# Adding a graph network's output in halves of 16-row chunks: 37 accumulating DMAs of 4 KB rows in place of 74 of 2 KB rows

## The chip, the cores and the metric

One core of a Trainium2 chip runs the kernel. The metric is the device time of one execution in microseconds. Engines are named as in the profile: PE is TensorE, DVE VectorE, ACT ScalarE, POOL GpSimd, SP SyncE, which only issues DMAs here.

## The reference

A graph with 100,000 nodes of 64 features and 25,000 edges (`src`, `dst`), in float32, passes through two layers, each added to its input.

```python
h = jnp.maximum(_layernorm(x), 0.0)
# attention over edges: rows = src, cols = dst, 4 heads of 16
q, k, v = h[rows] @ Wq, h[cols] @ Wk, h[cols] @ Wv
exp_att = exp(clip(einsum('ehd,ehd->eh', q, k), -10, 10))
att = exp_att / (segment_sum(exp_att, rows)[rows] + 1e-08)
x = x + segment_sum(att * v, rows)
h = jnp.maximum(_layernorm(x), 0.0)
# two SAGE layers, each: mean over a node's incoming edges of h[src]
h1 = relu(mean_by_dst(h[src]) @ W1l + b1 + h @ W1r)
x = x + mean_by_dst(h1[src]) @ W2l + b2 + h1 @ W2r
```

## The kernel before

The edges are 49 batches (`ROUNDS`) of 512, as 4 tiles of 128. The kernel has three stages over them, and GpSimd's indirect DMAs carry the edges' data in each.

In the first (b = 0 to 48) GpSimd gathers the rows of `x` for both ends of each edge and scatters attention sums into `att_sums` with an accumulating DMA; sums of edges with equal keys are formed on TensorE by a matrix of equalities. In the same time SP writes zeros into `att_sums` and `agg_sums`, and the bias `b2` (tile `b2all`) into those rows of `out` that are later added to. In the second stage GpSimd gathers from `att_sums` and scatters into `agg_sums`; beside it the nodes go through in 49 chunks of 2,048 rows (128 partitions of 16 rows; the last chunk has 1,696 rows on 106 partitions), and the new x is written to `x1_dram`.

The third stage is the one that the change touches most. The nodes go through in 98 units of 1,024 rows: 128 partitions of 8 rows (`R8`), 2 KB each. Unit 97, the last, has 672 rows on 84 partitions. For each unit s SP loads the rows of `x1_dram` into one of `NX` = 12 buffers (`load_x1(s)`, tile `xa`, line 390) and the aggregated sums into one of 4 `cat` buffers (`load_agg(s)`, line 395). VectorE normalises (`node_cat`, lines 636 to 657), TensorE transposes (1036) and multiplies (1054, 1067), ScalarE copies and applies relu (931, 925), and VectorE adds the result to x (`output(s)`, line 788), which counts `y_read`. On TensorE the second layer of a unit comes behind the transposes of the next one.

What happens to an output depends on s. The first `DIRECT` = 24 units are stored by SP into `out` as they are (`store_direct`). The next `KEPT` = 49 are kept in SBUF (tile `slots`, a view of `big`). The last 25 stay in `xa`. Meanwhile GpSimd gathers from `agg_sums` for the edges' part, and then scatters 49 batches of edge messages into `out` (`scatter_out`, line 463), each of 4 DMAs of 128 rows of 256 B. Only after all of these have landed does it add the kept and the last units to `out` by accumulating DMAs of 128 rows of 2 KB (`add`, line 550): one last unit, then two kept ones, and so on, 74 in all. A buffer `xa` of a last unit is free for unit s + 12 when its add has landed.

SP's own order in the third stage is, for iteration s: `store_direct(s - 1)`, `load_agg(s + 3)`, a load of a row of keys, and `load_x1(s + X_AHEAD)` with `X_AHEAD` = 8. A wait in one of them holds all that follow.

At the start SP loads `src` and `dst` (127 partitions of 196 values, and one last partition) into `src_key` and `dst_key`, lines 309 and 310, then ten small arrays, then writes the zeros. VectorE waits for all four key DMAs (line 586), GpSimd for what VectorE makes of them.

Of the kernel before, what the change touches and what calls it, by code (L numbers as in the profile page):

```python
# [7 lines left out]
P = 128  # L8
# [35 lines left out]
UNIT = P * R8  # L44
UNITS = N // UNIT
UTAIL = (N - UNITS * UNIT) // R8
DIRECT = 24
KEPT = ROUNDS
LAST = UNITS + 1 - DIRECT - KEPT
NX = 12  # L50
X_AHEAD = 8
# [3 lines left out]
assert UNITS * UNIT + UTAIL * R8 == N  # L55
# [6 lines left out]
def gnn_kernel(nc, x, src, dst, Wq, Wk, Wv, W1l, b1, W1r, W2l, b2, W2r, out):  # L62
# [5 lines left out]
    with ctx:  # L68
# [51 lines left out]
        unit_row = sb("unit_row", [P, UNITS + 1], i32)  # L120
# [136 lines left out]
        last_out = [sem(f"last_added{n}") for n in range(NX)]  # L257
# [39 lines left out]
        ALL = DIRECT + KEPT + LAST  # L297
# [5 lines left out]
        def _(sp):  # L303
            last = E - (P - 1) * COLS
            for key, given in ((src_key, src), (dst_key, dst)):
                flat = key[:].rearrange("p a b -> p (a b)")
                if key is src_key:
                    sp.wait_ge(s_fill, 2)
                sp.dma_start(flat[0:P - 1, :], given[0:(P - 1) * COLS].rearrange("(p c) -> p c", c=COLS)).then_inc(s_keys, 16)
                sp.dma_start(flat[P - 1:P, 0:last], given[(P - 1) * COLS:E].rearrange("(p c) -> p c", p=1)).then_inc(s_keys, 16)  # L310
# [31 lines left out]
            for c in range(ROUNDS):  # L342
# [4 lines left out]
                for u in range(begun, min(DIRECT + (UNITS + 1 - DIRECT) * (c + 1) // ROUNDS, UNITS + 1)):  # L347
                    sp.dma_start(unit_of(out, u), unit_rows(b2all, u)).then_inc(s_out, 16)
                    begun = u + 1
            assert begun == UNITS + 1  # L350
# [51 lines left out]
            def store_direct(s):  # L402
                sp.wait_ge(y_read, s + 1)
                sp.dma_start(unit_of(out, s), xa[s % NX].rearrange("p r d -> p (r d)")).then_inc(direct_out[s % NX], 16)
# [19 lines left out]
            sp.wait_ge(kept_out, 16 * KEPT)  # L424
            for n in range(NX):
                sp.wait_ge(last_out[n], 16 * len([s for s in range(DIRECT + KEPT, ALL) if s % NX == n]))
            sp.wait_ge(s_out, 16 * (UNITS + 2 - DIRECT))

        @block.gpsimd
        def _(pool):  # L430
# [10 lines left out]
            G_.iota(unit_row[:], pattern=[[P, UNITS + 1]], base=0, channel_multiplier=1).then_inc(s_mask, 1)  # L441
# [95 lines left out]
            pool.wait_ge(s_out, 16 * (UNITS + 2 - DIRECT))  # L537
# [17 lines left out]
            for f in range(LAST):  # L555
                s = DIRECT + KEPT + f
                pool.wait_ge(y_read, s + 1)
                after_waits()
                add(s, xa[s % NX].rearrange("p r d -> p (r d)"), last_out[s % NX])
                for t in range(2 * f, min(2 * f + 2, KEPT)):  # L560
                    add(DIRECT + t, slots[:, t, :], kept_out)

        @block.vector
        def _(dve):
# [243 lines left out]
            dve.wait_ge(s_out, 16 * (UNITS + 2 - DIRECT))  # L808
# [14 lines left out]
        def _(act):  # L823
# [20 lines left out]

            A.preload_act_table_set("natural_log_exp_and_others")
# [286 lines left out]
```

## Time and profile before

| | us |
|---|---|
| median of 3 runs | 2387.43 |
| lowest, highest | 2382.07, 2392.35 |
| profiled execution: its own time | 2397.01 |
| profiled execution: span from first to last instruction | 2395.3 |
| GpSimd busy in the span | 1863.8 (78%) |
| TensorE, VectorE, ScalarE busy | 1459.0, 1292.1, 812.4 |

The rows of the profile are from the one profiled execution, so sums made from them are compared with its own span and time. GpSimd's busy time is that of its DMA instructions, in which it writes the descriptors; the bytes are moved by 16 DMA engines, whose share the profile gives apart.

### The profile page before, as it was taken

Reading aid. Unit: us, or ns where it says so; the run is one execution under the profiler, and the core shown is the slowest. Engines: PE = TensorE matmul, PEld = TensorE weight load, DVE = VectorE, ACT = ScalarE, POOL = GpSimd, SP = SyncE. Lnnn points to the kernel's source line nnn. Section 1 sums busy time; section 2 is a strip of 40 time slices with the busy share of each in tenths; the row PEclk is TensorE's granted clock in tenths of the full one; section 3 lists DMA queues with packets and bytes.
Section 4 is the critical chain, followed back from the end, with each engine's and each line's share of the span. In section 5 each row is a group of like instructions: output and inputs, shape, how many; then the busy total and the mean of one; then the engine's idle time right before and its main releaser. Section 6 shows DMA issues by size and latency. Waiting matters only on the chain. (4 is left out here: it accounts for less than half of the span.)

```text
span 2395.3 us, 29186 instructions
## 1 busy us (share of the span) xinstructions
PE 1459.0 (61%) x8164; PEld 1137.2 (47%) x8164; DVE 1292.1 (54%) x5481; ACT 812.4 (34%) x2209; POOL 1863.8 (78%) x1462
## 2 busy tenths in 40 slices
PE   2466666666666653333333333379989889988783
PEld 1344444444444443232323232246767777777562
DVE  4365545655656636555555656447545444454662
ACT  2556552222222212222222222146434434344452
POOL 6778778777778776788888888777778877876787
PEclk9788777888888875555555555589989899999896
DMA  8944434544444536665656565456555455555799
GB/s 299 335 98 104 98 90 92 113 99 95 114 101 101 127 72 179 186 176 145 177 151 170 155 168 154 87 146 188 134 85 98 85 88 95 95 93 91 125 233 140
DMA packets 312680, 322.29 MB, mean 135 GB/s; under 512 B 210908, under 2 KB 215266, under 8 KB 312520
## 3 DMA queue, kind: packets, MB, share of 16 engines
q1 hardware_dynamic: 177560, 229.28, 29.1%
q0 software_dynamic: 120416, 65.25, 24.4%
q10 hardware_dynamic: 14544, 25.90, 3.6%
q8 instruction: 67, 1.10, 0.2%
q14 instruction: 93, 0.76, 0.1%
HBM read 175.46 MB, written 144.82 MB: 134 GB/s over the span
## 5 line engine op out<-in xcount | busy, mean ns | idle before, releaser
L957 PE MATMUL bank<-h_e,same 128*128 128x64 f32 x1960 | 350.7, 358 | 436.8 <-DVE same L620 434.6
L957 PEld LDWEIGHTS bank<-h_e,same 128*128 128x128 f32 x1960 | 338.8, 270 | 444.8 <-ACT h_e L912 442.4
L452 POOL DMA_INDIRECT got<-in_x,x_rows x352 | 342.7, 974 | 116.2 <-issue 100.9
L463 POOL DMA_INDIRECT out<-sums,dst_row x196 | 318.9, 1627 | 96.9 <-issue 96.3
L463 POOL DMA_INDIRECT agg_sums<-sums,dst_row x196 | 330.6, 1687 | 77.0 <-issue 59.8
L463 POOL DMA_INDIRECT att_sums<-sums,sum_row x196 | 313.8, 1601 | 69.4 <-issue 58.7
L1054 PE MATMUL bank<-catT,w 128*128 128x512 f32 x490 | 265.5, 625 | 58.8 <-ACT catT L931 58.8
L1067 PEld LDWEIGHTS bank<-w2r,gT 128*128 128x128 f32 x1568 | 213.5, 199 | 93.3 <-issue 81.9
L452 POOL DMA_INDIRECT got<-att_sums,src_key x196 | 200.8, 1025 | 62.1 <-issue 49.7
L452 POOL DMA_INDIRECT big<-agg_sums,src_key x196 | 196.5, 1003 | 65.0 <-issue 59.2
L657 DVE SCALAR_TENSOR_TENSOR area<-work,rstd 128x512 f32<-128x512 f32 x98 | 68.0, 694 | 318.9 <-issue 283.5
L931 ACT COPY catT<-bank 128x512 f32<-128x512 f32 x245 | 142.5, 581 | 263.0 <-PE bank L1036 260.9
L999 PE MATMUL bank<-big 128*128 128x391 bf16 x392 | 153.3, 391 | 127.6 <-DVE big L708 124.8
L1067 PE MATMUL bank<-w2r,gT 128*128 128x64 f32 x1568 | 207.5, 277 | 0.0
L843 ACT COPY sums<-bank 128x256 f32<-128x256 f32 (+1 forms) x147 | 55.3, 376 | 436.1 <-PE bank L957 323.1
L620 DVE SCALAR_TENSOR_TENSOR same<-key_row,keys_f,upto 128x128 f32<-128x128 f32 (+3 forms) x392 | 193.0, 547 | 8.0 <-DMA key_row<-key_dram 8.0
L925 ACT ACTIVATE gT<-bank,b1c 128x512 f32<-128x512 f32 x245 | 168.7, 689 | 59.7 <-PE bank L1054 55.0
L636 DVE BATCH_NORM_STATS2 stats<-got 128x6 f32<-128x64 f32 x352 | 48.8, 211 | 249.7 <-DMA got<-in_x,x_rows 249.7
L957 PE MATMUL bank<-vals,same 128*128 128x68 f32 x980 | 140.3, 307 | 65.5 <-DVE vals L676 65.4
L985 PE MATMUL bank<-big 128*128 128x392 bf16 x392 | 104.6, 446 | 109.8 <-ACT big L874 80.8
L957 PEld LDWEIGHTS bank<-vals,same 128*128 128x128 f32 x980 | 133.1, 219 | 75.3 <-DVE vals L676 75.2
L1036 PE MATMUL bank<-ident,area 128*128 128x128 f32 x784 | 125.2, 285 | 57.3 <-DMA area<-agg_sums 31.2
(133 smaller groups left out, 2700.3 us busy)
## 6 DMA issues: line engine op xcount, KB each, us to landing
att_sums<-work SPq DMA_DIRECT2D x49, 552.5 KB
area<-att_sums SPq DMA_DIRECT2D x48, 544.0 KB, 4.8
agg_sums<-work SPq DMA_DIRECT2D x49, 520.0 KB, 3.0
key_row<-key_dram ACTq DMA_DIRECT2D x98, 256.0 KB, 4.7
area<-x_dram SPq DMA_DIRECT2D x97, 256.0 KB, 4.4
area<-agg_sums SPq DMA_DIRECT2D x97, 256.0 KB, 4.6
area<-in_x SPq DMA_DIRECT2D x48, 512.0 KB, 3.6
x_dram<-area SPq DMA_DIRECT2D x48, 512.0 KB, 2.7
```

The lines of the kernel that those rows point to most:

```text
L452: pool.indirect_dma_start(out=to, out_offset=None, in_=table, in_offset=bass.IndirectOffsetOnAxis(ap=row, axis=0)).then_inc(s, 16)
L463: pool.indirect_dma_start(out=table, out_offset=bass.IndirectOffsetOnAxis(ap=row_of(j), axis=0), in_=values[:, j, :], in_offset=None, comp ...
L620: ins = V.scalar_tensor_tensor(out=same[b % 2][:, pieces(j):pieces(j + 1)], in0=key_row[b % 2][:, 0:w], scalar=keys_f[:, b, j:j + 1], in1= ...
L657: return V.scalar_tensor_tensor(out=to, in0=of, scalar=0.0, in1=bcast(rstd[:, 0:n], D), op0=ALU.max, op1=ALU.mult)
L925: A.activation(gT[g % 2][:], G[g % 2], ACT.Relu, bias=b1c[:, 0:1]).then_inc(g_ready, 1)
L931: A.copy(catT[g % 2][:], CATT[:, g % 2, :]).then_inc(catT_copied, 1)
L957: ins = T.matmul(to[:, i * width:(i + 1) * width], same[b % 2][:, pieces(j) + i * P:pieces(j) + (i + 1) * P], values[:, j, :], start=(j == ...
L985: ins = T.matmul(HIST[:, h, 0:HI + 1], low[i % 2][:, t, h * P:(h + 1) * P], high[i % 2][:, t, :], start=(c == 0), stop=(c == COLS - 1))
L999: T.matmul(HIST[:, c % 2, 0:HI], one, hist_hi[:, h, :], start=(h == 0), stop=False)
L1036: ins = T.transpose(CATT[:, g % 2, t * P:(t + 1) * P], of(t), ident[:])
L1054: T.matmul(G[g % 2], w1[:], catT[g % 2][:], start=True, stop=True).then_inc(g_done, 1)
L1067: ins = T.matmul(to[:, o:o + D], gT[g % 2][:, t * P:(t + 1) * P], w2r[:], start=not direct, stop=not direct or (q == 1 and t == 3))
```

## The change

Units become halves of the 16-row chunks: unit u is 8 of the 16 rows of each partition of chunk u // 2, so a unit's rows are 2 KB pieces 4 KB apart in DRAM. There are 98 units as before, but units 96 and 97 now have 106 partitions each. 24 are stored directly, 48 kept, 26 last. Two neighbours lie side by side in SBUF (in `slots` or in `xa`) and are added to `out` by one DMA of 128 rows of 4 KB. The order of the adds is four kept pairs, one last pair, then two kept pairs and a last one in turn until the 24 kept pairs are used up, then last pairs alone: 37 adds. `X_AHEAD` is 4. The semaphores `last_added` are one for each pair of buffers. At the start the two DMAs of `src` stay on SP and wait for one fill, and those of `dst` are issued by ScalarE ahead of its table load.

```diff
-UNITS = N // UNIT
+UNITS = 2 * (FULL + 1)
 DIRECT = 24
-KEPT = ROUNDS
-LAST = UNITS + 1 - DIRECT - KEPT
+KEPT = ROUNDS - 1
+LAST = UNITS - DIRECT - KEPT
 NX = 12
-X_AHEAD = 8
+X_AHEAD = 4
...
         def unit_of(t, u):
-            if u == UNITS:
-                return t[UNITS * UNIT:N, :].rearrange("(p r) w -> p (r w)", r=R8)
-            return t[u * UNIT:(u + 1) * UNIT, :].rearrange("(p r) w -> p (r w)", r=R8)
+            chunk = chunk_of(t)[0][u // 2] if u // 2 < FULL else chunk_of(t)[1]
+            return chunk[:, u % 2 * R8 * D:(u % 2 + 1) * R8 * D]
 
         def unit_rows(tile, u):
-            return tile[0:UTAIL if u == UNITS else P]
+            return tile[0:P if u // 2 < FULL else TAIL]
...
-            for key, given in ((src_key, src), (dst_key, dst)):
-                flat = key[:].rearrange("p a b -> p (a b)")
-                if key is src_key:
-                    sp.wait_ge(s_fill, 2)
-                sp.dma_start(flat[0:P - 1, :], given[0:(P - 1) * COLS].rearrange("(p c) -> p c", c=COLS)).then_inc(s_keys, 16)
-                sp.dma_start(flat[P - 1:P, 0:last], given[(P - 1) * COLS:E].rearrange("(p c) -> p c", p=1)).then_inc(s_keys, 16)
+            flat = src_key[:].rearrange("p a b -> p (a b)")
+            sp.wait_ge(s_fill, 1)
+            sp.dma_start(flat[0:P - 1, :], src[0:(P - 1) * COLS].rearrange("(p c) -> p c", c=COLS)).then_inc(s_keys, 16)
+            sp.dma_start(flat[P - 1:P, 0:last], src[(P - 1) * COLS:E].rearrange("(p c) -> p c", p=1)).then_inc(s_keys, 16)
...
-                        sp.wait_ge(last_out[s % NX], 16 * ((s - NX - DIRECT - KEPT) // NX + 1))
+                        sp.wait_ge(last_out[s % NX // 2], 16 * ((s - NX - DIRECT - KEPT) // NX + 1))
...
-            out8 = out.rearrange("(n r) w -> n (r w)", r=R8)
+            out16 = out.rearrange("(n r) w -> n (r w)", r=ROWS)
 
-            def add(u, of, s):
-                pool.indirect_dma_start(out=out8, out_offset=bass.IndirectOffsetOnAxis(ap=unit_row[:, u:u + 1], axis=0),
+            def add(c, of, s):
+                pool.indirect_dma_start(out=out16, out_offset=bass.IndirectOffsetOnAxis(ap=chunk_row[:, c:c + 1], axis=0),
                                         in_=of, in_offset=None, compute_op=ALU.add).then_inc(s, 16)
...
-            for f in range(LAST):
-                s = DIRECT + KEPT + f
-                pool.wait_ge(y_read, s + 1)
+            pool.wait_ge(y_read, DIRECT + KEPT)
+            kept = 0
+            for f in range(LAST // 2):
+                for t in range(kept, min(KEPT // 2, 4 + 2 * f)):
+                    add(DIRECT // 2 + t, slots[:, 2 * t:2 * t + 2, :].rearrange("p t w -> p (t w)"), kept_out)
+                    kept = t + 1
+                s = DIRECT + KEPT + 2 * f
+                pool.wait_ge(y_read, s + 2)
                 after_waits()
-                add(s, xa[s % NX].rearrange("p r d -> p (r d)"), last_out[s % NX])
-                for t in range(2 * f, min(2 * f + 2, KEPT)):
-                    add(DIRECT + t, slots[:, t, :], kept_out)
+                n = s % NX
+                add(s // 2, area[:, n * HALF:(n + 2) * HALF], last_out[n // 2])
...
+            last = E - (P - 1) * COLS
+            flat = dst_key[:].rearrange("p a b -> p (a b)")
+            act.wait_ge(s_fill, 2)
+            A.dma_start(flat[0:P - 1, :], dst[0:(P - 1) * COLS].rearrange("(p c) -> p c", c=COLS)).then_inc(s_keys, 16)
+            A.dma_start(flat[P - 1:P, 0:last], dst[(P - 1) * COLS:E].rearrange("(p c) -> p c", p=1)).then_inc(s_keys, 16)
             A.preload_act_table_set("natural_log_exp_and_others")
```

## Rows read from the trace of the kernel before

**Rows 1.** The page: busy time of the engines, and two strips of 40 slices

```profile
PE 1459.0 (61%) x8164; PEld 1137.2 (47%) x8164; DVE 1292.1 (54%) x5481; ACT 812.4 (34%) x2209; POOL 1863.8 (78%) x1462
...
POOL 6778778777778776788888888777778877876787
...
DMA  8944434544444536665656565456555455555799
```

**Rows 2.** GpSimd's waits: for what, us in total, times, longest

```profile
POOL got L452 <- issue: 150.6, 494, 0.3
```

**Rows 3.** Order of time, first 15 us: start, us, engine, instruction [idle before]

```profile
3.23 4.44 SPq L310 DMA_DIRECT2D dst_key<-in_dst  x1
...
12.57 0.36 DVE L586 TENSOR_SCALAR x_rows<-src_key 128x196 int32<-128x196 int32 x1 [9.25 <-DMA dst_key<-in_dst]
...
14.14 1.27 POOL L452 DMA_INDIRECT got<-in_x,x_rows  x1 [9.20 <-DVE x_rows L586]
```

**Rows 4.** Groups of GpSimd's instructions: count, busy us, mean ns, idle before

```profile
L463 POOL DMA_INDIRECT out<-sums,dst_row x196 | 318.9, 1627 | 96.9 <-issue 96.3 <-DMA out<-sums,dst_row 0.6
...
L550 POOL DMA_INDIRECT out<-big,unit_row x49 | 77.7, 1585 | 14.9 <-issue 14.6 <-DVE area L788 0.3
```

**Rows 5.** The chain that ended last, on the page, by line

```profile
POOL out L550 4%; POOL out L463 0%; POOLq L68 0%; POOLq L449 0%
```

**Rows 6.** Order of time on GpSimd: first two and last two adds

```profile
2248.23 1.90 POOL L550 DMA_INDIRECT out<-area,unit_row  x1 [2.38 <-issue]
2250.44 1.55 POOL L550 DMA_INDIRECT out<-big,unit_row  x1 [0.30 <-issue]
...
2384.38 1.55 POOL L550 DMA_INDIRECT out<-area,unit_row  x1 [0.30 <-issue]
2386.24 1.55 POOL L550 DMA_INDIRECT out<-big,unit_row  x1 [0.31 <-issue]
```

**Rows 7.** Order of time on VectorE: outputs of units 72, 73, 79, 80, 97

```profile
2219.27 0.69 DVE L788 TENSOR_TENSOR big<-area,bank 128x512 f32<-128x512 f32 x1 [0.52 <-PE bank L1067]
...
2223.55 0.69 DVE L788 TENSOR_TENSOR area<-area,bank 128x512 f32<-128x512 f32 x1 [0.52 <-PE bank L1067]
...
2249.23 0.69 DVE L788 TENSOR_TENSOR area<-area,bank 128x512 f32<-128x512 f32 x1 [0.52 <-PE bank L1067]
...
2267.44 0.69 DVE L788 TENSOR_TENSOR area<-area,bank 128x512 f32<-128x512 f32 x1 [1.93 <-PE bank L1067]
...
2356.27 0.69 DVE L788 TENSOR_TENSOR area<-area,bank 128x512 f32<-128x512 f32 x1 [2.11 <-PE bank L1067]
```

**Rows 8.** SP's queue: longest wait from 2225 us, and the load behind it

```profile
SPq L390 <- DMA out<-area,unit_row: 22.5, 1, 22.5
...
2253.77 0.52 SPq L395 DMA_DIRECT2D area<-agg_sums  x1
```

**Rows 9.** Busy us (instructions) by stretch, then granted clock, DMA share, GB/s

```profile
2260.00:2340.00 80.00, 65.08 (x389) 49.64 (x389) 47.80 (x209) 40.75 (x84) 67.20 (x43) 0.95 1.13 231
2362.00:2386.00 24.00, 0.00 (x0) 0.00 (x0) 0.00 (x0) 0.00 (x0) 20.20 (x13) 0.50 1.04 141
```

**Rows 10.** DMA issues from 2246 to 2356 us: KB, median us to landing

```profile
area<-agg_sums SPq DMA_DIRECT2D x16, 256.0 KB, 8.8
area<-x_dram SPq DMA_DIRECT2D x12, 256.0 KB, 5.8
```

**Rows 11.** First chunk's sums, issue and use; the line's median on the page

```profile
899.82 1.11 SPq L363 DMA_DIRECT2D area<-att_sums  x3
...
914.77 0.19 DVE L750 TENSOR_SCALAR zn<-area 128x64 f32<-128x64 f32 x1 [3.34 <-DMA area<-att_sums]
...
area<-att_sums SPq DMA_DIRECT2D x48, 544.0 KB, 4.8
```

**Rows 12.** Two early stretches, columns as in rows 9

```profile
20.00:80.00 60.00, 27.74 (x130) 18.28 (x131) 28.89 (x142) 30.36 (x85) 45.66 (x48) 0.84 1.03 383
2.00:9.00 7.00, 0.00 (x0) 0.00 (x0) 1.14 (x2) 0.11 (x1) 2.89 (x9) 1.00 0.07 20
```

More of the change, by code:

```diff
@@ L43 @@
 R8 = 8
-UNIT = P * R8
-UNITS = N // UNIT
-UTAIL = (N - UNITS * UNIT) // R8
+UNITS = 2 * (FULL + 1)
 DIRECT = 24
-KEPT = ROUNDS
-LAST = UNITS + 1 - DIRECT - KEPT
+KEPT = ROUNDS - 1
+LAST = UNITS - DIRECT - KEPT
 NX = 12
-X_AHEAD = 8
+X_AHEAD = 4
 AHEAD = 30
 EDGE_FROM = DIRECT - 3
-assert UNITS * UNIT + UTAIL * R8 == N
+assert DIRECT % 2 == KEPT % 2 == LAST % 2 == NX % 2 == 0
 def pieces(j):
@@ L119, in gnn_kernel @@
         lane = sb("lane", [P, 2])
-        unit_row = sb("unit_row", [P, UNITS + 1], i32)
+        chunk_row = sb("chunk_row", [P, FULL + 1], i32)
         cnt = sb("cnt", [P, ROUNDS, TILES])
@@ L256, in gnn_kernel @@
         kept_out = sem("kept_added")
-        last_out = [sem(f"last_added{n}") for n in range(NX)]
+        last_out = [sem(f"last_added{n}") for n in range(NX // 2)]
         def chunk_of(t):
@@ L295, in key_row_of @@
             return flat.rearrange("(a n) -> a n", a=1).broadcast_to([P, TILES * P])
-        ALL = DIRECT + KEPT + LAST
+        ALL = UNITS
         SAGE, OUT = ROUNDS, 2 * ROUNDS
@@ L346, in _ @@
                     load_lo_row(c - FIND_FROM + 1)
-                for u in range(begun, min(DIRECT + (UNITS + 1 - DIRECT) * (c + 1) // ROUNDS, UNITS + 1)):
+                for u in range(begun, DIRECT + (UNITS - DIRECT) * (c + 1) // ROUNDS):
                     sp.dma_start(unit_of(out, u), unit_rows(b2all, u)).then_inc(s_out, 16)
                     begun = u + 1
-            assert begun == UNITS + 1
+            assert begun == UNITS
             x_chunks, x_t = chunk_of(x)
@@ L403, in store_direct @@
                 sp.wait_ge(y_read, s + 1)
-                sp.dma_start(unit_of(out, s), xa[s % NX].rearrange("p r d -> p (r d)")).then_inc(direct_out[s % NX], 16)
+                sp.dma_start(unit_of(out, s), unit_rows(xa[s % NX], s).rearrange("p r d -> p (r d)")).then_inc(direct_out[s % NX], 16)
             for s in range(X_AHEAD):
@@ L423, in _ @@
                     load_x1(s + X_AHEAD)
[L424 to L427, printed above, removed]
+            sp.wait_ge(kept_out, 16 * KEPT // 2)
+            for n in range(NX // 2):
+                sp.wait_ge(last_out[n], 16 * len([s for s in range(DIRECT + KEPT, ALL) if s % NX == 2 * n]))
+            sp.wait_ge(s_out, 16 * (UNITS + 1 - DIRECT))
         @block.gpsimd
@@ L440, in _ @@
             G_.iota(lane_i[:], pattern=[[P, 2]], base=0, channel_multiplier=1).then_inc(s_mask, 1)
-            G_.iota(unit_row[:], pattern=[[P, UNITS + 1]], base=0, channel_multiplier=1).then_inc(s_mask, 1)
+            G_.iota(chunk_row[:], pattern=[[P, FULL + 1]], base=0, channel_multiplier=1).then_inc(s_mask, 1)
             pool.wait_ge(s_plain, 2)
@@ L536, in _ @@
                 pool.wait_ge(direct_out[n], 16 * len(range(n, DIRECT, NX)))
-            pool.wait_ge(s_out, 16 * (UNITS + 2 - DIRECT))
+            pool.wait_ge(s_out, 16 * (UNITS + 1 - DIRECT))
             for i in range(ROUNDS):
@@ L554, in _ @@
             pool.wait_ge(scattered, 64 * (OUT + ROUNDS))
-            for f in range(LAST):
-                s = DIRECT + KEPT + f
-                pool.wait_ge(y_read, s + 1)
+            pool.wait_ge(y_read, DIRECT + KEPT)
[6 more added lines that the diff above has]
+                pool.wait_ge(y_read, s + 2)
                 after_waits()
-                add(s, xa[s % NX].rearrange("p r d -> p (r d)"), last_out[s % NX])
-                for t in range(2 * f, min(2 * f + 2, KEPT)):
-                    add(DIRECT + t, slots[:, t, :], kept_out)
+                n = s % NX
+                add(s // 2, area[:, n * HALF:(n + 2) * HALF], last_out[n // 2])
+            assert kept == KEPT // 2
         @block.vector
@@ L807, in _ @@
             dve.wait_ge(s_z1, 16 * ROUNDS)
-            dve.wait_ge(s_out, 16 * (UNITS + 2 - DIRECT))
+            dve.wait_ge(s_out, 16 * (UNITS + 1 - DIRECT))
             node_cat(0)
```

## The prediction

> **What bounds the kernel now.** I read the page first for busy shares and for the strips over the span, then the end of the chain of waits, then GpSimd's own waits, then the order of time around the last 150 us and the first 15 us. GpSimd (POOL) is busy 78% of the span, more than any other engine, and its strip shows 6 to 8 tenths in every slice; the DMA strip stands at 9 only in the first slices and the last two [rows 1]. The missing fifth is no slack: 494 of the gaps before the gathers into `got` are 0.3 us of issue each [rows 2]. So GpSimd runs from its first gather at 14.14 us to the end, one indirect DMA behind the other. Its longest gap of another kind, 9.20 us, is at the start, before that first gather [rows 3].
>
> The price of one indirect DMA on GpSimd does not follow its bytes: a scatter into `out` of 128 rows of 256 B takes 1627 ns, an add of 128 rows of 2 KB takes 1585 [rows 4]. The chain that ended last consists of the adds of line 550 for 4% of the span [rows 5]: 74 adds, the first at 2248.23, the last at 2386.24, one each 1.86 us and hardly a gap [rows 6]. The end of the span, 2395.3, is 9.1 us after that last start. Compute has ended by then: the last output unit is added at 2356.27 [rows 7].
>
> Two more things are to be seen in the tail. Units come 4.28 us apart while nothing holds them (2219.27 to 2223.55), then unit 79 is at 2249.23 and unit 80 only at 2267.44 [rows 7]: SP stood 22.5 us in `load_x1` of unit 85, which wants the add of unit 73, and the sums of unit 81 are queued behind it and leave at 2253.77 [rows 8]. And the DMA engines are no longer idle: from 2260 to 2340 they move 231 GB/s at a share of 1.13, and with the adds alone from 2362 to 2386 141 GB/s at 1.04 [rows 9]. 141 GB/s is just 256 KB in 1.86 us, GpSimd's pace; what the engines could do with adds alone isn't to be seen.
>
> **The change part by part.**
>
> *37 adds of 512 KB for 74 of 256 KB.* (24 kept pairs, 13 of the last 26 units.) On GpSimd an add stays at 1.86 us with its gap, since between 256 B and 2 KB rows the price didn't rise [rows 4]; the other bound is twice that, if rows of 4 KB are made of two pieces. I take 1.86. GpSimd then needs 37 x 1.86 = 69 us where it needed 138. If that set the end, 69 us would go. It won't: the bytes are the same, and compute lies in the way.
>
> *DMA.* What has to move after 2248.2: 37 adds of 512 KB (19.4 million bytes) and both loads of the units from 84 to 97 (12 x 512 KB and 2 x 424 KB, 7.2 million), 26.6 million bytes in all. At the 231 GB/s of the mixed stretch that is 115 us. Lower bound of the price of one add: 1.86 us, DMA no limit; upper bound: twice the old one, 3.72 us, if an engine pays by byte at the pace seen. The mixed rate lies between (512 KB at 231 GB/s is 2.3 us), and is what these very engines did with adds and loads together; I take it.
>
> *Order and four ahead.* The first four adds are kept pairs, the fifth frees xa of units 72 and 73. Before, SP's wait for an add began eight units ahead of the compute; now `load_x1(84)` waits in iteration 80, so that the sums up to unit 83 are already loaded. Outputs run at 4.28 us to unit 82 (2249.23 + 3 x 4.28 = 2262) instead of to 79. Behind SP's wait then stand `load_agg(84)` and all later loads. The fifth add starts at 2255.7 and lands at about 2263 to 2267, so a stall of 10 to 20 us remains, three units later than before. Four units ahead are 17 us; a load of x1 lands in 5.8 us under adds [rows 10]: hidden. GpSimd's new wait for 72 outputs is met at 2219.27 at the latest, when output 72, the 73rd, is made [rows 7], and the first pairs' waits as well: nothing.
>
> *Compute.* From output 83 at the earliest (2264 + 5.8 + 8.8 for both loads [rows 10], less their overlap, + 4.9 as between the sums' landing and output 80 before: about 2277) fourteen units of 4.28 us end at 2337.
>
> *The last two units.* They are now halves of the last chunk, 106 partitions, where one unit of 84 was. The trace has loads of this shape: the sums of the first chunk, 450.5 KB on 106 partitions, issued at 899.82, are awaited until 914.77, 14.9 us, where the same line's 544 KB on 128 partitions land in 4.8 [rows 11]. That is 30 GB/s. Units 96 and 97 want 4 x 212 KB = 868 kB, so 28 us at that rate. Five units of compute (21 us) hide most; about 8 us show, by this lower price. Upper bound: packets under adds. One unit's 72 packets per engine land in 8.8 us, 0.12 us each; at two engines 954 packets would be 115 us.
> The Trainium skill, "DMA: Bandwidth & Descriptors", section "Why a DMA increments its semaphore by 16 and not by 1", says that such a copy uses the largest number of engines up to 16 that divides its outer dimension: 2 for 106, 14 for 84. This trace agrees, with its 14.9 against 4.8 us. By that rule this step costs what I have put in; with 16 engines the sum would be 8 us less.
>
> *Key arrays by two queues.* Before, four DMAs on SP; the second row DMA of `dst` takes 4.44 us to issue, and the first use of the keys is at 12.57 [rows 3]. From 2 to 9 us the engines move 20 GB/s at a share of 0.07, about one sixteenth: one engine carries both arrays; the zeroing that follows moves 383 GB/s over sixteen, 24 each [rows 12]. 199 kB at some 23 GB/s are 8.7 us, all of the wait. If the ACT queue's copy takes another engine, both arrays are there 4.3 us sooner, and as GpSimd has no slack until 2248 all of it reaches the end. If it is the same engine, nothing changes, and the weights and zeros that SP now issues some 5 us sooner may lie between its packets, up to 3 us late. The only row of this shape shows both arrays on one engine, so I take 0, bounds -4.3 and +3.
> The skill's same section says that the engines used on these queues are the lowest-numbered ones, whichever of the two queues issues; by it the sum is this 0 too, by separate engines it would be 4.3 us less. No run here shows which engines they are.
>
> *The rest.* Units' rows are the same 2 KB, now every 4 KB in DRAM: loads, direct stores and the 74 fills of `out`, as many as before. No row prices the pitch; they run beside GpSimd's unbroken chain of gathers and scatters, and I put 0, with 2 us either way.
>
> *Sum, on the profiled execution.* 2248.2 + 115 (bytes) + 8 (two-engine loads) + 7 (what is left of the last add's 9.1 once its own 2.3 are in the 115) = 2378, against 2395.3: 17 us less. That execution took 2397.0, the median of the three timed is 2387.4; the difference is applied to the median: **2370 us**.
>
> **The rivals.** 0.5% is 12 us, about what a measurement of this kernel can tell from no change.
>
> *A: DMA engines set the pace (forecast), 2370, own range 2358 to 2382.* For it: shares over 1 in the tail; against: landing times of adds and loads were steady, so there was room at 231.
>
> *B: compute paces.* A 4 KB row costs little more than one of 2 KB, and adds keep up. Output 97 at 2337 + 8 for the two-engine loads, + 9.1 for the add: 2354, 41 us less, so 2346. For it: the fixed part of a packet is paid half as often. Against: a share of 1.04 with only 141 GB/s.
>
> *C: nothing is won.* An add of 512 KB takes 3.72 us, on GpSimd or on the engines: 2248.2 + 36 x 3.72 + 9.1 = 2391, 4 us less: 2383. For it: same bytes, and 1.04 with adds alone.
>
> *D: slower, by the loads of units 96 and 97 on two engines behind queued adds.* If half of their 954 packets cost 0.12 us and the rest 0.033 (a key packet at 23 GB/s), it is 73 us and not 28: 2378 + 45 = 2423, 28 more than before: 2415. It decides from an average of 0.047 us a packet on (45 us), where the gain of 17 is used up.
>
> *E: the key copies run on two engines:* A less 4, 2366.
>
> **How the numbers follow.** A 0.42, B 0.15, C 0.23, D 0.13, E 0.04, other 0.03. The likeliest gives 2370. The range reaches from 2345, which leaves out half of B, to 2396, which leaves out D. Faster than 2375.5: B, E and most of A, 0.55; slower than 2399.4: D and part of the rest, 0.16; between: 0.29.
>
> **What would show it.** First add still near 2248; 37 of them near 1.55 us of GpSimd each, with waits between them on outputs; a combined rate of 220 to 250 GB/s until near the end; the outputs stalled once, after unit 82; loads of units 96 and 97 landing 10 us or more late with TensorE idle before them; first gather still at 14 us. I am wrong towards B if the adds land in 7 us throughout, towards C if GpSimd's add grows or the adds land after 20 us and more, towards D if the last two sums' loads take 30 us each.

## The result

The kernel after takes 2402.41 us (median of six, 2399.18 to 2404.73), the kernel before 2389.83 (six, 2382.07 to 2392.35): a ratio of 1.0057, 95% interval 1.0041 to 1.0073. The change makes it slower by 0.6%. The forecast was 2370, with a range up to 2396.

The profiled execution of after took 2404.1 us with a span of 2402.4. The page, as in [rows 1]:

```profile
PE 1462.3 (61%) x8164; PEld 1144.5 (48%) x8164; DVE 1295.3 (54%) x5481; ACT 812.3 (34%) x2209; POOL 1794.2 (75%) x1425
...
POOL 6778777777777766788888888777788777876731
...
DMA  8844444544444536665656666367455555555894
```

GpSimd is busy 69.6 us less, 37 adds fewer; its strip ends in 3 and 1 and that of DMA in a 4, where both were full before. So the end has gained idle time and no speed. Then GpSimd's two groups of adds (columns as in [rows 4]), then its first two adds, the one with the longest wait, and the last.

```profile
L545 POOL DMA_INDIRECT out<-big,chunk_row x24 | 38.9, 1622 | 9.4 <-issue 9.4
...
L545 POOL DMA_INDIRECT out<-area,chunk_row x13 | 20.4, 1569 | 81.7 <-DVE area L788 80.2 <-issue 1.5
```

```profile
2245.32 1.55 POOL L545 DMA_INDIRECT out<-big,chunk_row  x1 [2.38 <-issue]
2247.18 1.55 POOL L545 DMA_INDIRECT out<-big,chunk_row  x1 [0.30 <-issue]
...
2299.78 1.55 POOL L545 DMA_INDIRECT out<-area,chunk_row  x1 [18.77 <-DVE area L788]
...
2391.83 1.55 POOL L545 DMA_INDIRECT out<-area,chunk_row  x1 [10.71 <-DVE area L788]
```

An add costs GpSimd what it did, 1.55 us and a 0.30 gap, and there are 37 of them. The time that this frees has turned into waiting: 80.2 us for outputs of VectorE, where the 49 adds of [rows 4] waited 0.3 us for them. The first add starts 2.9 us earlier than in [rows 6], the last 5.6 us later. From the first add to the end of the span it is 157.1 us, against 147.1 before; I use this stretch below, since it leaves out how early the adds start, which varies (see before_again).

The outputs on VectorE of units 79 to 83, 96 and 97, to be held against [rows 7]:

```profile
2245.04 0.69 DVE L788 TENSOR_TENSOR area<-area,bank 128x512 f32<-128x512 f32 x1 [0.52 <-PE bank L1072]
2249.33 0.69 DVE L788 TENSOR_TENSOR area<-area,bank 128x512 f32<-128x512 f32 x1 [0.53 <-PE bank L1072]
2253.61 0.69 DVE L788 TENSOR_TENSOR area<-area,bank 128x512 f32<-128x512 f32 x1 [0.53 <-PE bank L1072]
2274.68 0.68 DVE L788 TENSOR_TENSOR area<-area,bank 128x512 f32<-128x512 f32 x1
2298.29 0.69 DVE L788 TENSOR_TENSOR area<-area,bank 128x512 f32<-128x512 f32 x1 [0.76 <-PE bank L1072]
...
2387.55 0.69 DVE L788 TENSOR_TENSOR area<-area,bank 128x512 f32<-128x512 f32 x1 [8.78 <-PE bank L1072]
2390.34 0.69 DVE L788 TENSOR_TENSOR area<-area,bank 128x512 f32<-128x512 f32 x1 [2.11 <-PE bank L1072]
```

Unit 80 now comes at 2249.33 and not at 2267.44: the stall has moved, as forecast. But units 82 and 83 take 21.1 and 23.6 us where a free unit takes 4.3. Over the 17 units from 80 to 97 the outputs are 68 us later than 4.29 us each would make them: 42 at units 82 to 84, 14 at 91, 13 at 95 and 96. The last output is at 2390.34, 34 us later than in [rows 7], and now it holds the last add.

The stretches say the same, columns as in [rows 9]:

```profile
2262.00:2300.00 38.00, 7.00 (x28) 5.38 (x28) 7.34 (x32) 4.51 (x10) 16.23 (x11) 0.55 1.07 215
2300.00:2340.00 40.00, 32.76 (x196) 25.40 (x196) 25.49 (x112) 20.62 (x42) 19.29 (x12) 0.88 1.09 234
2340.00:2366.00 26.00, 20.09 (x112) 15.42 (x112) 14.38 (x64) 11.77 (x24) 6.50 (x4) 0.79 0.82 167
2366.00:2400.00 34.00, 13.78 (x74) 10.54 (x74) 5.23 (x19) 6.08 (x11) 3.10 (x2) 0.73 0.31 58
```

In the first two stretches the engines do move 215 to 234 GB/s, the forecast's rate. In the first 38 us TensorE works for 7. In the last 34 the engines are at a share of 0.31: the bytes have been moved early, and what is left waits for compute.

The chain that ended last, in order of time (start, us, what), and SP's queue in the stall (columns as in [rows 8]), show who holds whom:

```profile
2252.75 9.44 DMA out<-area,chunk_row
2262.21 9.37 DMA area<-x_dram
2271.61 1.12 DVE stats L636 x8
2274.77 16.49 issue
2291.26 1.09 PE bank L1041 x4
...
2334.17 11.24 issue
...
2350.99 24.00 DMA area<-x_dram
```

```profile
2262.21 0.32 SPq L385 DMA_DIRECT2D area<-x_dram  x1
2262.57 1.33 SPq L390 DMA_DIRECT2D area<-agg_sums  x1
2263.95 4.19 SPq L385 DMA_DIRECT2D area<-x_dram  x1
2268.18 3.64 SPq L390 DMA_DIRECT2D area<-agg_sums  x1
2271.86 18.99 SPq L385 DMA_DIRECT2D area<-x_dram  x1
```

The add of units 72 and 73 lands at 2262.2, SP issues the rows and the sums of unit 84 at once, the rows are there after 9.4 us, but the sums only when TensorE starts again at 2291.3, 29 us after their issue. SP itself stands 18.99 us in one issue in that time; that its queue was full and took no more is my reading, and not shown.

At the start nothing has moved. Window from 2 to 9 us, and first use of the keys and first gather, against [rows 12] and [rows 3]:

```profile
2.00:9.00 7.00, 0.00 (x0) 0.00 (x0) 1.14 (x2) 1.28 (x1) 2.84 (x9) 1.00 0.18 44
```

```profile
13.02 0.36 DVE L586 TENSOR_SCALAR x_rows<-src_key 128x196 int32<-128x196 int32 x1 [9.71 <-DMA dst_key<-in_dst]
...
14.59 1.28 POOL L447 DMA_INDIRECT got<-in_x,x_rows  x1 [9.70 <-DVE x_rows L586]
```

### The profile page after: what moved, and what is told of

It reads as the page before. It is cut to its first block and busy times, and to the rows that moved or that the text cites. A ratio compares the mean times of both kernels' runs of the same rounds, so it can differ in the third digit from the quotient of the medians.

```text
span 2402.4 us, 29134 instructions
## 1 busy us (share of the span) xinstructions
PE 1462.3 (61%) x8164; PEld 1144.5 (48%) x8164; DVE 1295.3 (54%) x5481; ACT 812.3 (34%) x2209; POOL 1794.2 (75%) x1425
## 5 line engine op out<-in xcount | busy, mean ns | idle before, releaser
L458 POOL DMA_INDIRECT agg_sums<-sums,dst_row x196 | 323.8, 1652 | 79.9 <-issue 60.5
```

Source lines behind the costliest of these rows:

```text
L458: pool.indirect_dma_start(out=table, out_offset=bass.IndirectOffsetOnAxis(ap=row_of(j), axis=0), in_=values[:, j, :], in_offset=None, comp ...
```

## The experiments

**Theory T:** a DMA engine serves its queues by turns of packets, not by bytes. A packet is here what the profile counts as one: a 4 KB row of an add, a 2 KB row or a 256 B piece of a load. With adds of 4 KB rows queued without a gap, each packet of a load waits for a 4 KB packet, and the 64 packets of 256 B in a unit's sums cost as much as 64 rows of the adds. **Rival S:** the 106-partition units at the end, on two engines. **Rival K:** the key arrays' new queues delay what follows. **Rival O:** the order, with kept pairs first.

The packets from 2274 to 2296 us of after, by queue (q0 carries GpSimd's DMAs, q1 SP's; packets, MB, share of 16 engines), are the row on which T rests:

```profile
q0 software_dynamic: 1151, 4.19, 95.4%
q1 hardware_dynamic: 1151, 0.52, 12.3%
```

1151 and 1151, while the bytes stand 8 to 1 and the engines' time 95.4% to 12.3%: neither bytes nor time are shared equally, the counts are. 1151 over 16 engines are 72 packets each, one unit (64 of sums, 8 of rows; the counts also hold one packet more for each DMA and engine, as the 5184 packets of the 36 adds from 2246 to 2390 us show: 9 per engine and add), in 22 us: 0.306 us for a pair of packets. 72 such pairs are a unit's 22 to 24 us. The Trainium skill, "DMA: Bandwidth & Descriptors", section "Queues, rings and completion order", says that an engine goes round between the queues that have work, packet by packet, where a packet holds several descriptors. The equal counts agree with going round, if a turn holds as many of the profile's packets on either queue; how many it holds isn't shown here. Before, from 2262 to 2300, the same two rows are

```profile
q0 software_dynamic: 2899, 5.27, 77.1%
q1 hardware_dynamic: 7691, 3.51, 34.6%
```

2.65 load packets to one add packet. The median times from issue to landing of the adds from 2270 to 2290 us, before and then after, show where a backlog stood:

```profile
out<-big,unit_row POOLq DMA_INDIRECT x7, 7.0
```

```profile
out<-big,chunk_row POOLq DMA_INDIRECT x4, 19.8
```

Before, the adds land in 7 us from the first on, so the engines keep up with GpSimd's one add each 1.86 us, and the loads had turns without a row of an add beside them. In after the time grows, from 8.5 us for the kept adds up to 2258 to these 19.8.

All runs, with medians beside the kernel before on the same chip; the last column is from one profile of each, first add to end of span:

| version | us | ratio to before, 95% | first add to end |
|---|---|---|---|
| before | 2389.83 | | 147.1 |
| before_again | 2389.55 | 0.9994 (0.9979 to 1.0010) | 145.3 |
| after | 2402.41 | 1.0057 (1.0041 to 1.0073) | 157.1 |
| keys_alone | 2390.33 | 1.0003 (0.9988 to 1.0019) | 146.4 |
| tail_first | 2394.16 | 1.0023 (1.0004 to 1.0042) | 144.1 |
| sums_aside | 2400.56 | 1.0034 (1.0012 to 1.0057) | 151.6 |
| pairs_first | 2402.55 | 1.0050 (1.0032 to 1.0068) | 152.2 |
| two_kb | 2414.16 | 1.0104 (1.0077 to 1.0131) | 167.8 |
| rings | 2404.06 | 1.0076 (1.0051 to 1.0101) | 161.7 |
| paced2 | 2414.40 | 1.0108 (1.0080 to 1.0135) | 167.9 |
| staged_tail | 2387.28 | 1.0003 (0.9987 to 1.0019) | 133.2 |
| two_kb_tail | 2394.34 | 1.0039 (1.0023 to 1.0055) | 146.5 |
| tail_pairs | 2389.59 | 1.0016 (0.9999 to 1.0033) | 139.9 |
| rings_tail_pairs | 2386.33 | 0.9994 (0.9975 to 1.0012) | 134.9 |
| ahead_eight | 2417.62 | 1.0135 (1.0109 to 1.0160) | 166.7 |
| paced2_tail | 2402.36 | 1.0061 (1.0039 to 1.0082) | 146.2 |
| paced3_tail | 2398.42 | 1.0052 (1.0029 to 1.0075) | 141.2 |
| staged_pairs | 2382.14 | 0.9963 (0.9942 to 0.9984) | 125.1 |

### keys_alone: the kernel before with the keys by two queues

Its edit is the hunk of the change at `src_key` and `dst_key`, and nothing else.

> The kernel before, with only the copies of the key arrays changed (src on SP, dst on ACT). If both queues' copies run on the same DMA engine, the first gather stays at 14 to 15 us and the time within 2 us of before. If they run on two engines, first gather near 10 us and 4 us less.

Measured: 2390.33 us, ratio 1.0003. The keys are first used at 12.85 us (12.57 before). Rival K is out. From 2 to 9 us it shows a share of 0.18 and 45 GB/s, more than the 0.07 and 20 of [rows 12], because SP now issues the weights from 2.02 us on and the first zeros at 8.54. The keys are no earlier, which fits one engine for both queues; which engines they ran on isn't shown.

### tail_first: the 106-partition chunk as units 0 and 1

```diff
-            chunk = chunk_of(t)[0][u // 2] if u // 2 < FULL else chunk_of(t)[1]
+            chunk = chunk_of(t)[0][u // 2 - 1] if u > 1 else chunk_of(t)[1]
...
-            return tile[0:P if u // 2 < FULL else TAIL]
+            return tile[0:P if u > 1 else TAIL]
```

> The changed kernel, with the 106-row chunk as units 0 and 1 in place of 96 and 97. If the last two units' loads on two engines cost what the trace of after shows between outputs 94 and 97 (13 us more than at 4.28 us a unit), 13 us less than after: 2389. If that wait only covers another one (the adds still queued), less than 3 us.

Measured: 2394.16 us (2389 expected), and 144.1 us from the first add to the end, 13.0 less than after. Output 97 comes at 2379.79, and the last four units keep their 4.29 us. So S is part of the cause, 13 us of the tail; the stall at units 82 to 84 is untouched by it. The stretch is now below before's 147.1, and the ratio 1.0023 in place of 1.0057: against before, the change is slower mostly by this shape.

### sums_aside: sums of units 84 to 95 loaded as 2 KB packets into an idle tile

```diff
+                if 84 <= s < 96:
+                    sp.dma_start(got[s % NB][:], unit_of(agg_sums, s)).then_inc(agg_in[s % NB], 16)
+                    return
```

> The changed kernel, but the sums of units 84 to 95 are loaded with the same bytes as 128 packets of 2 KB into an unused tile (the computation then takes old sums for these units), in place of 1024 packets of 256 B. Theory 1, a DMA engine takes one packet of each queue in turn, so that each of 72 packets of a unit waits for a 4 KB row of an add: now 16 packets wait, the stalls before outputs 82 to 84 and 91 shrink from 56 us to 15 or 20, time near 2365. Theory 2, the engines' bytes are the limit (215 GB/s, nearly all adds): stalls as before, 2400 within 4 us.

The kernel leaves out bringing these sums to where they are used, so its output is wrong. Measured: the same bytes in 16 packets per engine and unit, and the stalls behind output 82 are gone; the 21.0 us before output 82 are there as in after, so they don't come from these sums. Outputs on VectorE from unit 82 on:

```profile
2278.65 0.68 DVE L791 TENSOR_TENSOR area<-area,bank 128x512 f32<-128x512 f32 x1
2285.10 0.68 DVE L791 TENSOR_TENSOR area<-area,bank 128x512 f32<-128x512 f32 x1
2291.47 0.68 DVE L791 TENSOR_TENSOR area<-area,bank 128x512 f32<-128x512 f32 x1
2298.08 0.68 DVE L791 TENSOR_TENSOR area<-area,bank 128x512 f32<-128x512 f32 x1
```

6.4 us a unit, up to unit 93: 16 turns of 0.4 us. The two queues have equal counts here too, 2236 packets of adds and 2233 of loads from 2280 to 2330 us. With after's 23.6 us for 72 turns this is the clearest support of T: bytes and adds are equal in the two, only the number of load packets and the tile that they go to differ. But every unit now pays 2 us over 4.29, so that outputs 82 to 93 are 40 us late in all where after's are 56, not the 15 to 20 expected. And the time, 2400.56 where 2365 was expected, hardly fell, because the two-engine loads of units 96 and 97 now met queued adds (SP stood 26.88 us in one issue at 2339.79).

### pairs_first: last pairs ahead of the kept ones

```diff
-                for t in range(kept, min(KEPT // 2, 4 + 2 * f)):
+                for t in range(kept, (0 if f < 4 else 2 * (f - 3) if f < LAST // 2 - 1 else KEPT // 2)):
```

> The changed kernel with another order of the 37 adds: the first four last pairs at once, then two kept pairs before each further last pair, the rest of the kept pairs before the final one. Theory 1 with the burst of kept adds as its cause: xa buffers come free 7 us after the first add and loads of units 84 to 91 meet fewer queued adds; 20 to 30 us less than after, 2375 to 2382. Theory 2: bytes as before, at most 5 us less. If a single add between the loads is enough to starve them, within 5 us of after as well.

Measured: 2402.55 us, as after. Outputs 82 and 83 came at 2266.18 and 2285.43, relative to the first add 13.0 and 17.3 us sooner than in after, and output 97 at 2378.97; but ten adds were issued only after output 95, at 2365.83. By itself the order gains 5 us of the stretch (152.2) and nothing in the median that can be told, where 20 to 30 us were expected: the stalls of 19.2 us before output 83 and 20.6 before 90 show that a backlog without the burst of kept adds holds a load as well.

### two_kb: each pair added by two DMAs of 2 KB rows

```diff
-                pool.indirect_dma_start(out=out16, out_offset=bass.IndirectOffsetOnAxis(ap=chunk_row[:, c:c + 1], axis=0),
-                                        in_=of, in_offset=None, compute_op=ALU.add).then_inc(s, 16)
+                for h in range(2):
+                    pool.indirect_dma_start(out=out8, out_offset=bass.IndirectOffsetOnAxis(ap=chunk_row[:, 2 * c + h:2 * c + h + 1], axis=0),
+                                            in_=of[:, h * R8 * D:(h + 1) * R8 * D], in_offset=None, compute_op=ALU.add).then_inc(s, 16)
```

> The changed kernel with its halves, order and four ahead, but each pair added by two DMAs of 128 rows of 2 KB, 74 in all. Theory 1, the merged rows are what costs: GpSimd hands over one row of 2 KB per engine and 0.23 us again, the adds never queue, the loads land in 6 to 9 us, and the end is set by GpSimd as before: 147 us from the first add to the end, 2390. Rival, the 106-row units, the order or the halves cost it: 2399 or more.

Measured: 2414.16 us. The stall after unit 82 is gone, some 5.9 us a unit up to 93, and the queues from 2262 to 2300 are again at 2 to 1:

```profile
q0 software_dynamic: 2809, 5.10, 82.2%
q1 hardware_dynamic: 5594, 2.57, 26.7%
```

Then 35 us pass between outputs 94 and 95, with SP in the issue of the rows of unit 97:

```profile
2355.76 0.68 DVE L789 TENSOR_TENSOR area<-area,bank 128x512 f32<-128x512 f32 x1
2390.73 0.68 DVE L789 TENSOR_TENSOR area<-area,bank 128x512 f32<-128x512 f32 x1
```

```profile
2341.24 29.75 SPq L385 DMA_DIRECT2D area<-x_dram  x1
```

The expectation of 2390 missed because it priced these loads as in after. From the issue of unit 96's rows (2340.36) to the first transposes of unit 97 (2393.71) it is 53.3 us for 954 packets on each of two engines, 0.056 us a packet; in after, where five adds were issued from 2341 to 2381, the same is 2346.53 to 2380.99, 34.5 us, 0.036 a packet. This is the forecast's rival D, met in another version.

### rings: half of each unit's sums by the ACT queue

```diff
+                u = s + NB
+                if TWO <= u < ALL:
+                    A.dma_start(unit_rows(cat[u % NB], u)[:, R8 // 2:R8, 0, :],
+                                unit_of(agg_sums, u).rearrange("p (r d) -> p r d", d=D)[:, R8 // 2:R8]).then_inc(agg_half[u % NB], 16)
```

`TWO` is 84, and SP's own load is of the first half of the rows from there on.

> The changed kernel, where from unit 84 on half of each unit's sums is loaded by the ACT queue. Theory 1, an engine takes one packet from each queue in turn: a unit's loads need 40 turns of 0.33 us and not 72, so a stalled unit takes 14 us in place of 24, and the time falls by 8 to 15 us, to 2390. Rival, a queue of loads gets a share of bytes or of time, however many packets: within 4 us of after.

Measured: outputs at 2272.08, 2286.36, 2300.07 and 2314.16, 14.1 us each, as T has it for 40 turns and not 72. From 2286 to 2300 three queues take part:

```profile
q0 software_dynamic: 698, 2.53, 90.6%
q1 hardware_dynamic: 699, 0.40, 13.2%
q10 hardware_dynamic: 536, 0.13, 4.4%
```

698 and 699 again. The time did not fall by the 8 to 15 us expected (2404.06, and a stretch 4.6 us longer than after's): the stalls were shorter but more (units 82 to 85), and 20 us went at units 91 to 93, while SP stood 18.01 us in the issue of unit 97's rows.

### paced2: never more than two adds under way

```diff
+                if len(landed) >= IN_FLIGHT:
+                    pool.wait_ge(*landed[-IN_FLIGHT])
```

> The changed kernel, but GpSimd starts an add only when the add two before has landed. Theory 1: fewer rows are queued on an engine, gaps let the loads of 256 B through, the stalls before outputs 82 to 84 shrink from 42 us to 20 or less; adds go at some 3 us each, 111 us in all: 2385 to 2395. Rival, the depth of the adds' queue does not matter since one queued row is enough to hold a packet of a load: within 4 us of after, or slower by the adds' lower rate.

Measured: 2414.40 us, past the expected 2385 to 2395. Outputs 6 us apart from unit 82 to 93, so it is the backlog and not the 4 KB row as such that stalls the loads. The adds, 4.1 us apart (35 intervals from 2246.02 to 2389.68) and not 3, then lay over the loads of units 96 and 97, as in two_kb.

### staged_tail: 106 partitions first, sums by 2 KB rows and a ScalarE copy

The edit of tail_first, and from unit 84 (`STAGED`) on the sums go to `got` and from there to `cat`:

```diff
+                if s >= STAGED:
+                    if s >= STAGED + NB:
+                        sp.wait_ge(agg_copied, s - STAGED - NB + 1)
+                    sp.dma_start(unit_rows(got[s % NB], s), unit_of(agg_sums, s)).then_inc(agg_in[s % NB], 16)
+                    return
...
+                u = s + 1
+                if STAGED <= u < ALL:
+                    act.wait_ge(agg_in[u % NB], 16 * (u // NB + 1))
+                    A.copy(cat[u % NB][:, :, 0, :], got[u % NB][:].rearrange("p (r d) -> p r d", d=D)).then_inc(agg_copied, 1)
```

> The changed kernel with the 106-row chunk first, and the sums of units 84 to 97 loaded as 2 KB rows into an idle tile and copied into place by ScalarE. Theory 1: 16 turns of 0.4 us a unit, so outputs every 6.4 us while adds are queued, none at 24; output 97 near 2372 if the first add is at 2247, end 10 us later: 2384, 6 us less than the kernel before. Rival, the engines' total of bytes sets the end: no better than the same kernel without the copies, 2394.

Measured: 2387.28 us, ratio 1.0003. With S removed and the packets of T fewer, the stretch is 133.2 us, 24 less than after.

### two_kb_tail, tail_pairs, rings_tail_pairs, ahead_eight

The first three put edits above together; ahead_eight is after with `X_AHEAD = 8`.

> Both changes at once: each pair is added by two DMAs of 2 KB rows (74 in all), and the chunk of 106 partitions is made the first two units. If the 35 us between outputs 94 and 95 of the version with 2 KB rows alone came from the two-engine loads of units 96 and 97 behind queued adds, they are gone: outputs keep some 5.5 us a unit from 83 to the end, output 97 comes at 2360 to 2370, and the time falls from 2414 by about 30 us, to 2375 to 2390, the kernel before or better. If the many adds themselves held that version, it stays above 2400.

Measured: 2394.34 us; outputs keep their pace to unit 97, which comes 113.4 us after the first add (155.9 in two_kb), and the stretch is that of before, since GpSimd again issues 74 adds of 1.86 us: 146.5 us. The shape at the end cost two_kb 21 us of the stretch. The expected 2375 to 2390 was missed. Set against tail_first, this is the merge by itself, with layout, order and lookahead the same: 144.1 us and 1.0023 with 37 adds, 146.5 us and 1.0039 with 74. Merging neither wins nor loses anything clear: what GpSimd saves goes into the stalls of T.

> The kernel after, with the chunk of 106 partitions as the first two units and the pairs of the last units added ahead of the kept ones (two kept per pair from the fifth on, the rest before the final one). Rows stay 4 KB. If a load's packets each wait for one packet of an add, the stalls shrink only where no kept add is queued: output 97 at some 2365, against 2379.8 with the chunk first alone and 2379.0 with the pairs first alone. The end is then set by the engines that add what is left, 2380 to 2388. If order and shape don't add up, it is 2394 as with the chunk first alone.

Measured: 2389.59 us, against 2380 to 2388 expected, stretch 139.9. Output 97 at 2364.27, as expected, and still two stalls of some 20 us, before outputs 83 and 90. Order and shape add up: 5 and 13 us, 17 in all.

> As the version with the chunk of 106 partitions first and the last units' pairs first, and half of each unit's sums from unit 84 come by the ACT queue, so that the two queues' packets are taken in turn and a unit's 72 packets per engine wait for some 40 add packets and not 72. Output 97 at 2360 or before, end 2375 to 2385. If the second queue takes its turns from the row loads and not from the adds, no difference from the version without it.

Measured: 2386.33 us, just past the range of 2375 to 2385, stretch 134.9; 5 us less than without the second queue.

> The kernel after with the row loads eight units ahead of the compute in place of four, and nothing else. SP's wait for the first pair then comes four units earlier, in front of the sums of units 80 to 83: the outputs stand still from output 79 on and not from 82. If the outputs' stalls set the end, up to three units' time (13 us) is lost: 2405 to 2417. If the engines' bytes set it, the time is the same, 2402, or less by what the earlier row loads gain.

Measured: 2417.62 us, 15 more than after (19 by the ratios, 10 in the stretch). The stall comes before output 79, and is one of 49 us (2242.78, then 2291.91). So of the parts of the change "four units ahead" is a help, of 10 to 19 us.

### paced2_tail, paced3_tail, staged_pairs, before_again

> The kernel after with never more than two adds under way (GpSimd waits until the add before the last has landed) and the chunk of 106 partitions as the first two units. If backlog and the two-engine loads are the whole cause, outputs keep some 6 us a unit from 82 to 97 (to about 2363), 37 adds at some 3 us end 111 to 120 us after the first, and the run ends 125 to 132 us after the first add, 15 to 20 us less than the 147 of the kernel before: 2372 to 2382. If the adds' own landing with only two under way holds it, the end is past 140 us and the time that of the kernel before or more.

Measured: 2402.36 us, stretch 146.2: the second of its alternatives. Outputs came 6.3 us apart to unit 95, but an add waits for the one before the last, and with two under way they are 3.77 us apart (36 intervals from 2254.27 to 2389.93). Its last add, at 2389.93, still waited 2.05 us for the landing of one before it.

> As the version with two adds under way and the chunk of 106 partitions first, with three under way. If a short backlog already costs the loads their turns, outputs come more slowly (8 to 10 us a unit where kept adds are queued) and the end is later than with two; if the engines stand idle between adds with two, this one is 3 to 8 us faster: 2368 to 2380.

Measured: 2398.42 us, stretch 141.2. Outputs 83 to 88 are 9.7 us apart, in the expected 8 to 10: three under way are already a backlog. The time missed its range of 2368 to 2380. With two or three under way, pacing trades one wait for the other, and gives no gain.

> The kernel after with the chunk of 106 partitions first, the pairs of the last units ahead of the kept ones, and the sums of units 84 to 97 loaded as 2 KB rows into an idle tile and copied to their place by ScalarE, so that a unit's loads are 16 packets per engine and not 72. If packet counts decide, the stalls of 19 and 20 us before outputs 83 and 90 of the version without the copies are gone, all outputs are there by 2355 relative to a first add at 2248, and the end is 125 to 133 us after the first add (133 with the kept pairs first): 2372 to 2385.

Measured: 2382.14 us, ratio 0.9963, 95% interval 0.9942 to 0.9984: the only version faster than both kernels, by 0.4% than before and by 0.9% than after (0.9963 over 1.0057). The stretch is 125.1 us. Two windows of it, one with adds and loads, one with adds alone, and its last two adds:

```profile
2262.00:2340.00 78.00, 65.28 (x386) 49.69 (x385) 50.26 (x223) 45.78 (x95) 36.85 (x23) 0.93 1.06 248
2358.00:2375.00 17.00, 0.00 (x0) 0.00 (x0) 0.00 (x0) 0.00 (x0) 7.38 (x5) 0.50 1.07 210
```

```profile
2363.18 1.55 POOL L551 DMA_INDIRECT out<-big,chunk_row  x1 [0.30 <-issue]
2365.04 1.55 POOL L551 DMA_INDIRECT out<-area,chunk_row  x1 [0.30 <-issue]
```

GpSimd has issued everything by 2366.6, and the engines work off the rest, at 210 GB/s up to 2375. Here they are what bounds the tail, as the forecast had it for after. Their busy share is 1.07 at 210 GB/s here and 1.04 at 141 in [rows 9]: a share over 1 stands for no one rate in bytes, and the prediction's argument from it was weak.

> The kernel before, unchanged, with a profile of its own. The time is that of the kernel before within 0.2%. The first add, at 2248.2 in the profile shown, may come anywhere from 2237 to 2255, as in the profiles of the changed versions; what comes after it, 147.1 us, should be the same within 2 us, since GpSimd issues 74 adds with no gap. If that stretch varies by 5 us or more as well, single profiles can't tell versions 10 us apart.

Measured: 2389.55 us, ratio 0.9994, first add at 2242.12, stretch 145.3, 1.8 us less than in the first profile. So before's stretch, which GpSimd's pace sets, repeats to about 2 us, and the start of the adds to about 6. How well the other stretches repeat, no second profile shows.

## Why the prediction was wrong

*Right:* an add of 4 KB rows costs GpSimd 1.86 us with its gap; the first add stays near 2248 (2245.32); the engines move 215 to 234 GB/s in the mixed stretch, up to 2340; the keys by two queues give 0 (1.0003 alone). The rule of the Trainium skill quoted there ("DMA: Bandwidth & Descriptors", "Why a DMA increments its semaphore by 16 and not by 1") had the engines the same for both queues, and keys_alone agrees (first use at 12.85 us and not sooner). SP's wait ends at 2262.2, close to the 2263 to 2267 forecast, and it moved behind the sums of unit 83.

*The step that failed* is the term of 115 us, "what has to move after 2248.2" at 231 GB/s, with "a stall of 10 to 20 us" beside it that fits under it. It took the engines' time to be shared by bytes, so that a load lands in 5.8 or 8.8 us as in [rows 10], and only the total counts. The total rate was right. But the bytes of a stalled unit are the ones that come last: packets take turns, and behind a queue of 4 KB packets the 72 of a unit need 22 to 24 us. So the adds were moved early, the loads late, and the engines stood at 0.31 at the end for want of outputs. Measured, the stalls at units 82 to 84 and 91 are 42 and 14 us in place of one of 10 to 20. Of these, 17 us lie before output 82, are there with few packets too (21.0 us between outputs 81 and 82 in sums_aside, 21.1 in after), and are the stall that was forecast, SP's wait; the other 39 are what packets add, and 16 packets a unit in place of 72 bring them to 24. The outputs were to stall once; they stalled at 82 to 84, at 91 and at 95 and 96. First add to end was forecast as 130 us (115 + 8 + 7) and is 157.1. staged_pairs, which moves the same bytes in few packets, without the shape at the end and in another order, has 125.1: there the sum 115 + 7 holds, within 3 us.

A smaller error lies in the same place: output 82 was to come before the stall, at 2262. VectorE normalises the unit two further on before it, and stood at that until the rows of unit 84 had landed (the chain's stats at 2271.61), so output 82 was held too. The prediction named what is queued behind SP's wait, and not what is queued behind VectorE's.

*The two-engine loads* were put at 8 us and cost 13 (tail_first: 157.1 less 144.1). That is a second term too small: 28 us for the four loads are 0.029 us for each of the 954 packets, and they took 34.5, 0.036 each.

*The rivals.* D, slower by these loads behind queued adds, was to decide from 0.047 us a packet on. In after it is 0.036, so D's price was not reached. But its mechanism has a part: the two-engine loads cost 13 us of the stretch, and the change as a whole is 10 us longer than before, so without them the stretch is no longer than before's (tail_first, 144.1 us; its ratio is still 1.0023). T explains why nothing was won, S most of what was lost. In two_kb the price is 0.056, and that version is 1.0% slower than before. C (an add takes 3.72 us) is out: GpSimd takes 1.86, and the engines alone do 512 KB in 2.5 us (210 GB/s, staged_pairs' end). B (compute paces) is partly seen: 4 KB rows alone go at 210 GB/s, where [rows 9] have 141 with rows of 2 KB that GpSimd issued no faster; but in staged_pairs, the fastest version, the engines still end the run. None of the rivals had the mechanism that kept the gain away, a queue of large packets that starves a queue of small ones.

*What adds up*, each step from single profiles. From after's 157.1 us: the shape of the last units 13.0 (tail_first), packets of the sums 10.9 more (staged_tail), order 8.1 more (staged_pairs). Against before, the sum of the change is +10 us in this stretch and +12.6 between the medians.

*Open.* The medians improve less than the stretch. Median less stretch is 2243 us for before, 2245 for after, and 2248 to 2257 for the versions with 106 partitions first, 2257 for staged_pairs, whose tail gains 20 to 22 us on before and whose median gains 7. GpSimd's run from the first gather of stage three to the first add takes 677.9 and 674.2 us in the two profiles of before, 680.0 in after, 688.8 in staged_pairs. But tail_first, staged_tail, paced2_tail and two_kb_tail, whose edits beyond the shape only act on later units and on the adds, have 680.6, 689.1, 687.7 and 677.1 us in the same piece: it varies by 12 us from something else, and what that is stays open, as does whether any part of the edits slows it. Nor is each profile a typical execution: that of paced3_tail is the fastest of its eight (2388.88, median 2398.42), that of two_kb_tail the fastest of twelve (2385.43, median 2394.34). The forecast's 0 for the new places of the rows, 4 KB apart in DRAM, has no run of its own; two_kb_tail is 0.4% slower than before with the same stretch, so something outside the tail may cost a few us.

## What to carry to other kernels

Before you merge DMAs into fewer, larger ones, ask what shares the engines with them. Here, as long as the small adds drained in the time it took to issue them, the loads ran past; with a backlog of large packets every 256 B packet of a load waited for a large one. So where a backlog will stand, count a load's packets per engine, not its bytes. Give the loads that compute waits for few, long packets, or keep no backlog ahead of them. And put an odd shape that runs on few engines where nothing waits for it, not last.

## What the runs showed of the hardware

- Two queues with work got equal numbers of packets, 1151 and 1151 in 22 us, whether a packet was 4 KB or 256 B (after); 2236 and 2233 in 50 us with loads of 2 KB (sums_aside); 698 and 699 with a third queue beside them (rings).
- Accumulating DMAs of 4 KB rows alone moved 210 GB/s, 512 KB in 2.5 us (staged_pairs); with 2 KB load packets beside them the sum was 248 GB/s.
- The loads of two units of 106 partitions, 954 packets on each of two engines, went at 0.036 us a packet with few adds beside them (after) and at 0.056 with adds of 2 KB rows queued (two_kb), where SP stood 29.75 us in the issue of the second unit's rows.
